# Wider moving operands for the pieces, dots and narrow products of a tridiagonalisation

### What does this kernel compute?

```python
h = einsum('bnd,ed->bne', x, fc_in_w) + fc_in_b
for _ in range(8):                                  # Euler steps
    h = h + dt * (alph * 0.5 * (adj @ h - h) + h @ w_eff - h + x0)
x = layernorm(x + h)
L_norm = d_inv_sqrt[:, None] * (diag(deg) - A) * d_inv_sqrt[None, :]
_, U = eigh(L_norm)
agg = einsum('mn,bnd->bmd', U.T, x)
out = relu(agg @ W1 + b1) @ W2 + b2
x = layernorm(x + einsum('nm,bmd->bnd', U, out))
```

### What was edited?

The three moving columns of a piece are repeated to 63 (`REPEATS = 21`), except in the last piece of each output tile, and the pieces' results move to places 64 apart. The dots read 128 columns of the pending pairs and what stands behind them, except those of the last tile. The pivot row repeats its columns up to 128. The narrow matrix's product has its one column repeated to 128. The units of the Euler steps are spread over more columns, and the streams are given out anew: two at each place in the first eight columns, none in the columns with four tiles, three (one and two) in each column with one tile. What is read from the results is the same as before: the copies repeat or aren't read.

```diff
+PIECES = 128
+REPEATS = 21
+DOT_WIDTH = 128
@@
-            wanted = (0, 1, 1) if n_on > 1 else (0, 0, 0)
-            extra = (0, 0, 1) if n_on > 3 else (0, 0, 0)
+            wanted = (0, 0, 0) if n_on == 1 else (0, 0, 1) if n_on == 4 or n_on == 3 and panel else (0, 1, 1)
+            extra = (0, 0, 0)
+            if n_on == 1:
+                extra = (0, 1, 2)
             if k < 8:
-                wanted, extra = (0, 0, 0), (0, 3, 3)
+                wanted, extra = (0, 0, 0), (0, 2, 2)
@@
-                        nc.tensor.matmul(ps[4][:, 0:2 * npend], over(one), flat[:, tp, 2 * first:2 * k],
+                        repeats = DOT_WIDTH // (2 * npend)
+                        nc.tensor.matmul(ps[4][:, P:P + 2 * npend * repeats].rearrange("p (r l) -> p r l", r=repeats), over(one),
+                                         flat[:, tp, 2 * first:2 * k].unsqueeze(1).broadcast_to([P, repeats, 2 * npend]),
                                          start=True, stop=True).then_inc(pivot_row_ready, 1)
@@
-                            last = nc.tensor.matmul(ps[3][:, 16 + 3 * m:19 + 3 * m], parts[current[k]][:, q, j, m * P:(m + 1) * P],
-                                                    xsp16[:, j, :, 1], start=(j == tp and q == 0),
+                            repeats = 1 if j == T - 1 and q == PARTS - 1 else REPEATS
+                            last = nc.tensor.matmul(ps[3][:, PIECES + 64 * m:PIECES + 64 * m + 3 * repeats].rearrange("p (r c) -> p r c", c=3),
+                                                    parts[current[k]][:, q, j, m * P:(m + 1) * P],
+                                                    xsp16[:, j:j + 1, :, 1].broadcast_to([P, repeats, 3]), start=(j == tp and q == 0),
                                                     stop=(j == T - 1 and q == PARTS - 1))
@@
-                    last = nc.tensor.matmul(ps[2][:, 0:2 * npend + 3], over(x_of(j)), flat[:, j, 2 * first:2 * k + 3],
+                    width = DOT_WIDTH if j < T - 1 else 2 * npend + 3
+                    last = nc.tensor.matmul(ps[2][:, 0:width], over(x_of(j)), flat[:, j, 2 * first:2 * first + width],
                                             start=(j == tp), stop=(j == T - 1))
@@
-                        nc.tensor.matmul(ps[3][:, 0:1], narrow_mats[current[k]], x_of(tp),
+                        nc.tensor.matmul(ps[3][:, P:2 * P], narrow_mats[current[k]], over(x_of(tp)),
                                          start=True, stop=True).then_inc(y0_ready, 1)
```

More of the change, by code:

```diff
@@ L1401, in _ @@
                         nc.scalar.activation(am[:, 0:n_on * width].rearrange("p (t l) -> p t l", t=n_on)[:, :, 2 * npend:width],
-                                             ps[3][:, 16 + 3 * tp:16 + 3 * T].rearrange("p (t q) -> p t q", q=3),
+                                             ps[3][:, PIECES + 64 * tp:PIECES + 64 * T].rearrange("p (t q) -> p t q", q=64)[:, :, 0:3],
                                              ACT.Copy).then_inc(product_parts_ready, 1)
@@ L1640, in next_column @@
                 dve.wait_ge(pivot_row_ready, k)
-                h_.wait(narrow_sum(acorr, first, npend, ps[4], am[:, 216:432]))
+                h_.wait(narrow_sum(acorr, first, npend, ps[4][:, P:2 * P], am[:, 216:432]))
                 at = k + 1 - (T - 1) * P
@@ L1748, in wide_column @@
                     dve.wait_ge(pivot_row_ready, k)
-                    h_.wait(products(on, n_on, first, npend, ps[4], am[:, 216:432]))
+                    h_.wait(products(on, n_on, first, npend, ps[4][:, P:2 * P], am[:, 216:432]))
                 h_.post(own_column(k))
@@ L1799, in narrow_column @@
                     dve.wait_ge(y0_ready, k + 1 - narrow_from)
-                    tt(y[:, 0:1], ps[3][:, 0:1], corr[:, 0:1], ALU.add).then_inc(y_done, 1)
+                    tt(y[:, 0:1], ps[3][:, P:P + 1], corr[:, 0:1], ALU.add).then_inc(y_done, 1)
                 dve.wait_ge(signs_ready, 3 * k + 2)
```

### What did one profiled run look like?

One profiled execution on the slowest core, in us unless ns is written; L12 is line 12 of the kernel. 1 busy time (PEld: TensorE's weight loads), 2 busy tenths in 40 slices (PEclk: granted clock), 3 DMA queues, 4 the chain that ended last, 5 costly groups with the idle time before them and its releaser, 6 DMA issues.

```text
span 4297.5 us, 79434 instructions
## 1 busy us (share of the span) xinstructions
PE 3166.0 (74%) x22031; PEld 2432.4 (57%) x22031; DVE 2679.4 (62%) x15199; ACT 1115.6 (26%) x5033; POOL 1420.3 (33%) x6517
## 2 busy tenths in 40 slices
PE   8999999999999999998888987777213323221078
PEld 7778777767776876776777776666203222110034
DVE  4444444444554454455655557777888999989934
ACT  2322322232333333333333334443100000000012
POOL 4464434334444444455655553333100000000000
PEclk7665767665665565566876765555555656565589
DMA  2000000000000000000000000000000000000001
GB/s 56 2 2 2 2 2 2 2 2 2 2 2 1 2 2 1 1 2 6 2 1 2 2 1 1 1 1 1 28 0 1 0 0 0 0 0 0 0 0 40
DMA packets 14652, 18.51 MB, mean 4 GB/s; under 512 B 1664, under 2 KB 11008, under 8 KB 13952
## 3 DMA queue, kind: packets, MB, share of 16 engines
q1 hardware_dynamic: 14208, 13.42, 1.0%
HBM read 9.22 MB, written 4.19 MB: 3 GB/s over the span
## 4 chain that ended last, share of the span: by engine, by line
PE 56%; DVE 33%; issue 4%; ACT 3%; POOL 3%; DVEq 0%; DMA 0%; POOLq 0%; ACTq 0%
PE ps L765 10%; PE ps L726 9%; PE ps L699 5%; PE ps L677 5%; PE ps L691 5%; DVE h L2254 4%; PE ps L745 4%; PE ps L752 3%; PE ps L835 3%; PE ps L823 2%; DVE ps L1680 2%; DVE small L1669 1%; PE ps L1037 1%; ACT small L1379 1%; PE ps L821 1%
## 5 line engine op out<-in xcount | busy, mean ns | idle before, releaser
L765 PEld LDWEIGHTS ps<-UR 128*128 128x128 f32 x2552 | 516.8, 274 | 217.1 <-DVE UR L1825 93.2
L1674 DVE RECIPROCAL small<-small 128x1 f32<-128x1 f32 x511 | 83.7, 164 | 839.0 <-ACT small L1379 835.1
L765 PE MATMUL ps<-UR 128*128 128x41 f32 (+19 forms) x2552 | 487.1, 333 | 93.2 <-ACT UR L1419 70.7
L726 PE MATMUL ps<-ident 128*128 128x256 f32 x1130 | 455.2, 534 | 0.0
L1152 POOL TENSOR_SCALAR small<-small 128x1 f32<-128x1 f32 x511 | 118.2, 231 | 866.6 <-ACT small L1381 862.5
L752 PEld LDWEIGHTS ps<-cw,big 128*128 128x128 bf16 x11088 | 367.9, 104 | 6.8 <-issue 4.0
L745 PE MATMUL ps<-UR,ident 128*128 128x18 f32 (+2 forms) x1020 | 275.7, 357 | 120.5 <-DVE UR L1682 112.0
L752 PE MATMUL ps<-cw,big 128*128 128x3 bf16 x11088 | 342.1, 165 | 6.6 <-ACT cw L1366 3.9
L726 PEld LDWEIGHTS ps<-ident 128*128 128x128 f32 x1130 | 275.7, 268 | 87.0 <-issue 60.6
L835 PEld LDWEIGHTS ps<-small 128*128 128x128 f32 x766 | 183.0, 278 | 238.9 <-issue 220.4
L1753 DVE SCALAR_TENSOR_TENSOR small<-small,ps 128x1 f32<-128x1 f32 x383 | 84.3, 220 | 362.0 <-PE ps L835 356.9
(11 more groups left out here) (623 smaller groups left out, 7801.1 us busy)
## 6 DMA issues: line engine op xcount, KB each, us to landing
out<-xs SPq DMA_DIRECT2D x16, 256.0 KB, 2.3
m<-in_adj SPq DMA_DIRECT2D x1, 1024.0 KB, 5.5
before<-c_before SPq DMA_DIRECT2D x1, 1024.0 KB, 5.2
notafter<-c_notafter SPq DMA_DIRECT2D x1, 1024.0 KB, 7.3
sib<-c_sib SPq DMA_DIRECT2D x1, 448.0 KB, 3.4
own<-c_own SPq DMA_DIRECT2D x1, 384.0 KB, 3.2
big<-c_iota SPq DMA_DIRECT2D x1, 256.0 KB, 3.5
h<-c_lanes SPq DMA_DIRECT2D x1, 186.0 KB, 3.3
```

Of the source, the lines that this page charges most:

```text
L726: nc.tensor.matmul(ps[6 if place == 1 else 2][:, 2 * P:4 * P].rearrange("p (a d) -> p a d", a=2), ident[:, 0:P], ident[:, 0:P].unsqueeze(1 ...
L765: last = nc.tensor.matmul(ps[2][:, 0:2 * npend + 3], over(x_of(j)), flat[:, j, 2 * first:2 * k + 3], start=(j == tp), stop=(j == T - 1))
```

### How fast was the old version?

| | |
|---|---|
| median of 3 runs | 4299.89 us (4293.22 to 4311.85) |
| the profiled execution | 4299.29 us, span 4297.5 us |
| mean granted TensorE clock | 0.636 of full speed |
| TensorE busy | 3166.0 us, 74% of the span |
| VectorE busy | 2679.4 us, 62% |
| ScalarE busy | 1115.6 us, 26% |
| GpSimd busy | 1420.3 us, 33% |

### Did it help?

Faster: a run takes 13.5% less time than it did.

The changed kernel takes 3723.98 us (median of 4 runs, 3718.41 to 3731.1) against 4305.78 us before on the same chips: a ratio of 0.865 (0.862 to 0.868). The forecast was 3680 us, range 3560 to 3850, faster at 0.96.

A forecast was written before the change was run, and what follows sets the result against it. TensorE, busy for 74% of the span, was taken to bound the kernel at a lowered clock because too few columns stream. Stage savings summed to -618 us from 4299.3, giving 3681, stated as 3680; range 3560 to 3850.

The forecast's parts named there:

- The mechanism: TensorE's clock follows columns streamed, not busy time; 1110 per us holds a raised clock, 690 doesn't raise a lowered one.
- Rivals 2 and 4: 2: clock goes by busy time, 4195 us, chance 0.05; 4: repeated operands don't count, all stages half clock, 4800 us, 0.03.
- Rival 3: The one-tile stage alone stays at half clock, 697 us in place of 430, 3950 us in all; chance 0.06.
- four tiles: Stage of 119 four-tile columns: 5.14 us each at full clock, 612 us, plus 60 for half clock, 672 against 928.5.
- that of the pieces with four tiles: Pieces repeated 21 times in four-tile columns: 3 ns more each at full clock, 0.14 us a column.
- rival 1: Pieces' operands at four-byte steps read at half rate: +1.1 us a four-tile column, 3810 us in all; chance 0.08.
- the sign that I named: Pieces at L752 take near 28 ns at full clock and 52 at half.
- Columns in steps 2 to 4: Four-tile columns with panel work on TensorE, three of sixteen: 5.5 us in place of 6.84, losing a unit and a stream.
- Columns with two subtractions: Four-tile columns with two panel subtractions on DVE, three of sixteen: 5.8 us each at full clock.
- The allowance: Time at half clock with four tiles: 60 us, a tenth of the stage at 7.8 us a column in place of 5.14.
- Holding the clock: Granted clock of 9 or 10 tenths from 90 to 2700 us, dipping at small units and columns with two subtractions.
- One tile: One-tile columns: ordinary 3.54 to 3.2 us, mean 3.69 to 3.35, stage 425 us plus 5 for half clock; streams fit.

The follow-up runs named there:

- e1: Kernel after the change with all widening taken back, its units and streams kept: 4329.37 us, ratio to before 1.010.
- e4: Kernel after the change without the streams in one-tile columns, widened product and pivot row kept: 3757.61 us, ratio to before 0.880.
- e11: Kernel after the change with the one-tile columns' streams run through 32 of the array's 128 rows: 4070.18 us (one run).
- e2: Kernel after the change with widened operands kept, units and streams given out as before the change: 3766.42 us, ratio to before 0.881.
- e5: Kernel after the change, pieces reading 63 adjacent identity columns, so products differ: 4102.54 us (one run), only the columns comparable; ordinary four-tile column 4.89 us.
- e8: Kernel after the change with units moved within the panel's period and one stream beside each small unit: 3689.34 us, ratio to before 0.859.
- e10: Kernel after the change, two units in late panel steps, steps 2 to 4 unchanged, one or two streams beside small units: 3675.49 us, ratio to before 0.856.

### Why was the prediction right?

*The mechanism.* That the columns streamed, not the busy time, set the clock was read from rows 2 and 3, and e1, e4 and e11 show it from three sides: narrow operands in a busy TensorE, no streams, and streams through few rows each gave 0.50 to 0.64. That a column through 32 rows does less than one through 128 wasn't in the prediction; e11 added it. Rivals 2 and 4 fall with e1 and e2. Rival 3 didn't come: the stage held 1.00.

*The terms.* Predicted and measured, stage by stage: first eight 48 and 54.0; four tiles 672 and 728.3; three 624 and 626.2; two 605 and 586.1; one 430 and 435.0; the rest 1271.8 and 1269.5. They make the 49 us between 3681 and the profiled execution's 3729.6: the four-tile stage is 56 us too long and the first eight columns 6, the two-tile stage 19 too short. The term that was mis-sized most is that of the pieces with four tiles. I took +3 ns a piece at full clock, 0.14 us a column, and it measured +14 (25 to 39), 0.64; the ordinary column came out at 5.37, 0.62 above my 4.75. This is about half of the upper bound that I had kept in the range and in rival 1, whose cause (the steps of four bytes) was wrong; so the sign that I named, L752 near 28 ns at full clock, didn't come, and neither did rival 1's 50. e5 prices the excess over 29 ns: its four-tile stage is 33 us shorter at nearly the same clock. That is more than half of the 56, not all. With three tiles the longer pieces fit into the room before line 1638, as said: 4.29 against 4.28.

*The rest of that stage.* Columns in steps 2 to 4 took 6.20 us, not 5.5: 0.5 of it is the pieces, as e5's take 5.7. Columns with two subtractions (steps 5 to 7) I had sized at 5.8. At full clock they took 5.94 to 6.70 us, four of nine of them 6.48, and e5's are hardly shorter (5.93 to 6.77), so this isn't the pieces. One of steps 2 to 4, and two of steps 5 to 7:

```profile
735.50:741.69 6.19, 6.14 (x73) 4.30 (x71) 3.31 (x22) 2.29 (x12) 2.98 (x14) 1.00 0.01 3
754.10:760.58 6.48, 6.15 (x73) 4.31 (x71) 4.51 (x24) 2.70 (x13) 3.00 (x14) 1.00 0.00 1
666.75:672.69 5.94, 4.53 (x69) 3.80 (x66) 4.46 (x24) 2.71 (x13) 2.98 (x14) 1.00 0.01 3
```

The allowance erred the other way. A granted 0.89 is 160 of 728 us at half clock, 22 columns of 7.2 us, about as many as I had counted. But each costs some 1.8 us over its time at full clock, and not the 2.7 (7.87 - 5.14) that I took: by this estimate 40 us, not 60. So the stage's columns at full clock come to some 690 us, where the sum had 612. Part of that error was cancelled here, and part by the two-tile stage; that the total is off by only 1.3% is in part luck.

*Holding the clock.* The prediction looked for 9 or 10 tenths, with dips; measured are 0.89, 0.92, 0.93 and 1.00. The falls came where they were expected: at the small units (0.78 and 0.72), and with three tiles in the steps in which VectorE subtracts. e8 and e10 show it by lifting them, with streams and units put there.

*One tile.* 3.28 us for an ordinary column against 3.2; the mean is 3.42 against 3.35. The root's path shortened, and the streams fit.

### What carries over to other kernels?

In this loop, whose TensorE waits for other engines, the columns streamed through the array's full rows set the clock, and the busy time did not. The cheapest to add were those that hide under a weight load: eight float32 instructions with 128 columns took 1.00 us against 0.98 with 45, a bfloat16 piece with 42 columns in runs of three took 3 ns more than with 3, and one with 63 adjacent columns 4. Count what a column of the loop streams, at either level, before touching its busy time. And put work that must be done anyway into the gaps in which the clock falls, not only streams.

### What was not expected of the hardware?

A moving operand made of short runs was slow at full clock: pieces of 63 bfloat16 columns in 21 runs of three were 39 ns apart, with 63 adjacent columns 29; at half clock 48 of either took 2.59 us. And streams through 32 rows, at 98% busy, left the clock at 0.50, while the same number through 128 rows held 1.00.
